# Two quantised FFN stages: three full tiles instead of four, weights quantised on GpSimd, inner values scaled on ScalarE and rounded in blocks of tokens

## The chip, the cores and the metric

One Trainium2 chip, one core of it. The metric is the device time of one execution in microseconds. The core's engines are named as in the profile: PE (TensorE), DVE (VectorE), ACT (ScalarE), POOL (GpSimd) and SP (the queue that issues most DMAs).

## The reference, cut to what matters

Four layers, each an attention and a feed-forward part with a gated residual, on x of 8 x 256 tokens with 128 features. The change touches the feed-forward parts of layers 1 and 2, and a few loads in that of layer 3 (a mixture of 32 experts).

```python
def _act_fake_quant(x, clip_factor):                    # layer 1
    scale = sigmoid(clip_factor) * max(abs(x)) / 127
    return clip(round(x / scale), -128, 127) * scale
def _weight_fake_quant(w):                              # one scale per row
    scale = max(abs(w), axis=1) / 127
    return clip(round(w / scale), -128, 127) * scale
# layer 1, I = 352
xq = _act_fake_quant(x, clip_x)
gate = xq @ _weight_fake_quant(w_gate).T
up = xq @ _weight_fake_quant(w_up).T
h = _act_fake_quant(silu(gate) * up, clip_down)
out = h @ _weight_fake_quant(w_down).T
# layer 2, F = 512: the same with unsigned 8-bit activations (0..255), one weight matrix w1,
# quantised biases, relu in place of silu(gate) * up
...
x = x + tanh(g_ffn[1]) * layer1_ffn(layernorm(x))
```

Two things set the order of the work: the scale of x is a maximum over all of x, and the scale of h a maximum over all of h, so nothing of the second matmul can start before the last value of h is there.

## The kernel before, in words

The program is written by hand: each engine has a list of functions, one per stage, and stages are parted by barriers over all five engines (`Seat.barrier`). Inside a stage, engines wait for one another's semaphores; `Seat.link` makes an engine wait for its own last instruction. PSUM has eight banks, which PE fills in turn; `take` and `fill` keep count of who empties which ("A" for ACT, "D" for DVE).

The 2,048 tokens lie as 16 blocks of 128 tokens; tokens are on the partitions until the transposes, and on the free axis after them. An FFN stage (`ffn_sp`, `ffn_pool`, `ffn_dve`, `ffn_pe`, `ffn_act`) runs so, with the lines of the profile:

1. SP loads the weights (L1331). DVE normalises X into Qf (`ln_dve`), takes the maximum of Qf (L1386) and hands it to POOL, which forms the maximum over the partitions (`partition_all_reduce`, L1352) and hands it back.
2. DVE quantises x, the first weights w1 and the second weights w2, one after the other: scale (L1393, L1401, L1406), add and subtract a large constant to round (L1360), clip into bf16 (L1361); for weights also the maxima and reciprocals (L1398 to L1405). A barrier follows.
3. PE transposes xq, w1q and w2q (L1501, L1504, L1508); ACT and DVE copy them out of PSUM (L1482 to L1487, `empty` with `FFN_T = "ADAD"`). `p.settle()` lets PE start only after all four copies.
4. The main loop over 4 blocks of 512 tokens and 4 tiles of inner values (4 x 88 in layer 1, 4 x 128 in layer 2): PE multiplies (L1515), ACT applies silu (L1555) or relu (L1559), DVE multiplies gate and up into hT (L1428, layer 1 alone) and takes the maximum of each tile of hT (L1434).
5. DVE reduces the maxima (L1436), POOL again forms the maximum over the partitions, DVE makes the scale and a diagonal matrix of output scales (L1448).
6. DVE scales, rounds and clips hT, tile by tile over all 2,048 tokens (L1451, L1360, L1361). A barrier follows.
7. PE multiplies ones by the diagonal matrix (a row of output scales on every partition, `orow`, L1521 to L1524, copied by DVE, L1456) and then hq by w2T (L1531); DVE multiplies each block by the row and adds it to X (L1466, L1468). In layer 2 the bias row is added to X first (L1460).

In layer 3, `moe_sp` sends for each expert k a list of 320 token numbers to 80 partitions (`tokens(k)`, L1774) into a ring of eight, which DVE compares in `look` (L2070).

Of the kernel before, what the change touches and what calls it, by code (L numbers as in the profile page):

```python
# [18 lines left out]
P = 128  # L19
# [121 lines left out]
def flamingo(nc, T, out):  # L141
    with ExitStack() as ctx:
# [1149 lines left out]
        class Quant:  # L1292
            def __init__(self, gated, fb, names, gate):
                self.gated, self.fb, self.names, self.gate = gated, fb, names, gate
                self.F = 4 * fb
                self.nw = 2 if gated else 1

        QUANTS = [Quant(True, 88, ("L1_ffn_w_gate", "L1_ffn_w_up", "L1_ffn_w_down"), 5),
                  Quant(False, P, ("L2_ffn_w1", None, "L2_ffn_w2"), 6)]
# [26 lines left out]
        all_ask, all_done = sem("all_ask"), sem("all_done")  # L1326

        def ffn_sp(s, Q, lay):
# [4 lines left out]
            for _ in range(4):  # L1333
                s.barrier()

        def ffn_loads(Q):
            fb = Q.fb
            lay = [(w1[0:fb, i], T[Q.names[i]].rearrange("(k p) d -> p k d", p=fb)) for i in range(Q.nw)]
# [7 lines left out]
        def ffn_pool(g, Q):  # L1346
            g.count("in", len(ffn_loads(Q)))
            g.link(g.eng.memset(top1[:, 1:2], 0.0))
            g.barrier()
            for k in range(2):  # L1350
                g.eng.wait_ge(all_ask, g.count("all"))
                g.eng.partition_all_reduce(top1[:, k:k + 1], top1[:, k:k + 1], P, bass.bass_isa.ReduceOp.max  # L1352
                                           ).then_inc(all_done, 1)
                g.barrier()
            g.barrier()

        def round_clip(v, src, dst, tmp, lo, hi):
# [15 lines left out]
        def everywhere(v, k):  # L1373

            v.eng.drain().then_inc(all_ask, 1)
            v.eng.wait_ge(all_done, v.count("all"))

        def ffn_dve(v, Q):
            d = v.eng
            fb, F, nw = Q.fb, Q.F, Q.nw  # L1380
# [6 lines left out]
            everywhere(v, 0)  # L1387
            if Q.gated:

                v.link(d.tensor_scalar(clip[:], clip[:], 1.0, None, ALU.add))  # L1390
                v.link(d.reciprocal(clip[:], clip[:]))
            act_scale(v, Q, 0)
# [15 lines left out]

            v.link(d.tensor_scalar(Sw, Sw, sx[0:fb, 0:1], None, ALU.mult))
            if not Q.gated:  # L1410

                v.link(d.reciprocal(iw1[:, 0], sw1[:, 0]))
                v.link(d.tensor_tensor(b1c[:], b1c[:], iw1[:, 0], ALU.mult))
                v.link(d.tensor_scalar(b1c[:], b1c[:], ROUND, ROUND, ALU.add, ALU.subtract))
                v.link(d.tensor_tensor(b1c[:], b1c[:], sw1[:, 0], ALU.mult))
            v.link(d.memset(most[:], 0.0))
            v.barrier()
            empty(v, "D", ffn_put_t(v, "D", Q), who=FFN_T)

            for c in range(4):  # L1420
                for k in range(4):
                    i = 4 * c + k
                    o = hT[0:fb, k, c * 512:(c + 1) * 512]
                    v.take("A", "D")
                    if Q.gated:
                        b = v.take("D", "D")
                        d.wait_ge(evac["A"], v.emptied["A"])
                        d.scalar_tensor_tensor(out=o, in0=bank[b][0:fb, :], scalar=sw1[0:fb, 1, k:k + 1],  # L1428
                                               in1=gact[0:fb, i % 2, :], op0=ALU.mult,
                                               op1=ALU.mult).then_inc(evac["D"], 1)  # L1430
                        d.wait_ge(evac["D"], v.emptied["D"])
                    else:
                        d.wait_ge(evac["A"], v.emptied["A"])
                    last = d.tensor_reduce(most[0:fb, i:i + 1], o, AX, ALU.max, **top)  # L1434
            v.link(last)
            v.link(d.tensor_reduce(top1[:, 1:2], most[:], AX, ALU.max))  # L1436
            everywhere(v, 1)
# [10 lines left out]
            v.link(d.tensor_scalar(diag[:, 0], ident[:], sw2[:, 0:1], g, ALU.mult, ALU.mult))  # L1448
            for k in range(4):
# [3 lines left out]
            v.barrier()  # L1453

            def rows_of(c, b):
                return d.tensor_copy(orow[:].rearrange("p a c -> p (a c)"), b[:, 0:2 * P])  # L1456
            empty(v, "D", rows_of, who="D")
            v.settle()
            if not Q.gated:
                v.link(d.tensor_tensor(X[:], X[:], bc(orow[:, 1].unsqueeze(1), [P, NT, D]), ALU.add))  # L1460
            v.settle()

            def add_rows(c, b):

                t = O[:, 4 * c:4 * c + 4, :]
                v.link(d.tensor_tensor(t, b.rearrange("p (t c) -> p t c", c=D),  # L1466
                                       bc(orow[:, 0].unsqueeze(1), [P, 4, D]), ALU.mult))
                return d.tensor_tensor(X[:, 4 * c:4 * c + 4, :], X[:, 4 * c:4 * c + 4, :], t, ALU.add)  # L1468
            empty(v, "D", add_rows, who="DDDD")
# [4 lines left out]
        def ffn_put_t(seat, me, Q):  # L1474

            fb = Q.fb
            cp = seat.eng.copy if me == "A" else seat.eng.tensor_copy

            def put(c, b):
# [3 lines left out]
                if c == 2:  # L1483
                    n = 4 * Q.nw * fb
                    return cp(w1T[:, 0:Q.nw, :, 0:fb].rearrange("p a k f -> p (a k) f"),
                              b[:, 0:n].rearrange("p (x f) -> p x f", f=fb))
                return cp(w2T[0:fb].rearrange("p k c -> p (k c)"), b[0:fb, 0:4 * P])  # L1487
            return put

        def ffn_pe(p, Q):  # L1490
            pe = p.eng
            fb, nw = Q.fb, Q.nw
            p.count("in", len(ffn_loads(Q)))
            p.barrier()
            p.barrier()
            p.settle()
            for c, w in enumerate(FFN_T):
                b = bank16[p.fill(w)]
                if c < 2:
                    for k in range(8):  # L1500
                        last = pe.transpose(b[:, k * P:(k + 1) * P], xq[:, 8 * c + k, :], identb[:, :])  # L1501
                elif c == 2:
                    for x in range(4 * nw):
                        last = pe.transpose(b[:, x * fb:(x + 1) * fb], w1q[0:fb, x // 4, x % 4, :],  # L1504
                                            identb[0:fb, 0:fb])
                else:
                    for k in range(4):
                        last = pe.transpose(b[0:fb, k * P:(k + 1) * P], w2q[:, k * fb:(k + 1) * fb], identb[:, :])  # L1508
                last.then_inc(full[w], 1)
            p.settle()  # L1510
            for c in range(4):
                for k in range(4):
                    for i, w in enumerate("AD" if Q.gated else "A"):
                        b = bank[p.fill(w)]
                        pe.matmul(b[0:fb, :], w1T[:, i, k, 0:fb], xqT[:, c * 512:(c + 1) * 512],  # L1515
                                  start=True, stop=True).then_inc(full[w], 1)
            p.barrier()
            p.settle()
            b = bank[p.fill("D")]
            for i in range(1 if Q.gated else 2):  # L1520
                last = pe.matmul(b[:, i * P:(i + 1) * P], ones[:, :], diag[:, i], start=True, stop=True,  # L1521
                                 skip_group_check=True)
            if Q.gated:
                last = pe.matmul(b[:, P:2 * P], ones[:, :], diag[:, 0], start=True, stop=True,  # L1524
                                 skip_group_check=True)
            last.then_inc(full["D"], 1)
            for c in range(4):
                b = bank[p.fill("D")]
                for t in range(4):
                    for k in range(4):  # L1530
                        last = pe.matmul(b[:, t * P:(t + 1) * P], hq[0:fb, k, (4 * c + t) * P:(4 * c + t + 1) * P],  # L1531
# [731 lines left out]
```

## Time and profile before

| what | us |
|---|---|
| median of 3 runs (lowest to highest) | 1911.79 (1910.23 to 1914.08) |
| the profiled execution | 1895.48 |
| its span, first to last instruction | 1893.7 |
| busy PE / DVE / ACT / POOL | 1307.7 / 1266.0 / 768.5 / 443.9 |
| layer 1 FFN, from the maximum of x to the last addition | 1157.87 to 1227.70 |
| layer 2 FFN, the same | 1418.84 to 1476.22 |

Times in the rows are microseconds from the span's start unless marked ns. The shares of the whole span say little here: the two FFN stages take 127.2 us together, and in them DVE is the engine that works while PE, ACT and POOL wait for it. How long an engine sat idle before an instruction, and what ended that, stands in square brackets at the end of a row of the timeline.

### The profile page before, as it was taken

What the parts mean: (1) busy time and instruction counts of PE and PEld (TensorE: products, weight loads), DVE (VectorE), ACT (ScalarE), POOL (GpSimd) and SP (SyncE); (2) the same over time, 40 slices, a digit from 0 to 9 for tenths busy, and PEclk for the clock granted to TensorE, in tenths of its full rate; (3) what the DMA queues carried; (4) which work ended last, traced back from release to release, by engine and by line L of the source; (5) the groups of instructions that cost most, each with busy time, mean ns of one, the idle gap of its engine ahead of it and who ended that gap; (6) DMA issues with size and microseconds to landing.
All of it is one profiled execution on the core that took longest, in us unless ns stands there. A gap on an engine that the chain in (4) does not pass through costs nothing. (4 is left out here: it accounts for less than half of the span.)

```text
span 1893.7 us, 31635 instructions
## 1 busy us (share of the span) xinstructions
PE 1307.7 (69%) x12111; PEld 902.8 (48%) x12112; DVE 1266.0 (67%) x2419; ACT 768.5 (41%) x1154; POOL 443.9 (23%) x620
## 2 busy tenths in 40 slices
PE   0788179999999991788888883339951488731483
PEld 0465156666666650455555551216641445411383
DVE  5565347777777767577777776847658767567554
ACT  1255237677776771233333322115532136610231
POOL 6343232222222201022222220043410210000263
PEclk9999579999999995899999996569985789965597
DMA  2243312222222212000000000022200132051464
GB/s 72 51 65 43 98 62 86 83 94 86 89 86 87 89 61 68 1 1 1 1 1 1 1 1 12 8 50 58 54 13 0 34 67 53 19 197 23 153 186 130
DMA packets 117272, 108.16 MB, mean 57 GB/s; under 512 B 44980, under 2 KB 102004, under 8 KB 116084
## 3 DMA queue, kind: packets, MB, share of 16 engines
q1 hardware_dynamic: 115076, 103.49, 20.0%
q0 software_dynamic: 2048, 2.65, 0.6%
q8 instruction: 99, 1.62, 0.4%
q14 instruction: 49, 0.40, 0.1%
HBM read 44.00 MB, written 8.71 MB: 28 GB/s over the span
## 5 line engine op out<-in xcount | busy, mean ns | idle before, releaser
L595 ACT ACTIVATE Pt<-bank 128x1024 f32<-128x1024 f32 (+1 forms) x384 | 366.1, 953 | 175.5 <-PE bank L539 173.8
L651 DVE TENSOR_REDUCE l0f_Mf<-bank 128x4 f32<-128x1024 f32 x192 | 234.6, 1222 | 107.6 <-PE bank L518 107.6
L559 PE MATMUL bank<-Pt,V 128*32 128x256 f32 (+1 forms) x3072 | 196.5, 375 | 10.6 <-POOL Pt L400 9.4
L1111 POOL TENSOR_TENSOR Psum<-Pt 128x512 f32<-128x512 f32 x64 | 82.3, 1285 | 308.6 <-ACT Pt L1230 308.6
L400 POOL TENSOR_SCALAR_AFFINE_SELECT Pt<-Pt 128x512 f32<-128x512 f32 x128 | 81.6, 637 | 172.7 <-ACT Pt L595 172.7
L559 PEld LDWEIGHTS bank<-Pt,V 128*32 128x32 f32 x3072 | 81.5, 111 | 81.9 <-issue 27.7
L1278 DVE RECIPROCAL st<-bank 128x256 f32<-128x256 f32 x64 | 112.0, 1749 | 6.8 <-PE bank L1191 6.7
L539 PE MATMUL bank<-l0f_QK 64*128 64x256 f32 x768 | 97.7, 333 | 19.3 <-DMA l0f_QK<-l0f_NMrow 18.8
L416 POOL CAST parts<-nodes 128x256 fp32r<-128x256 f32 x96 | 38.1, 397 | 305.7 <-PE bank L490 305.7
L1253 DVE TENSOR_TENSOR qk_lo<-bank,qk_hi 128x512 fp32r<-128x512 f32 x64 | 44.1, 689 | 96.9 <-ACT qk_hi L1222 96.9
L841 PE MATMUL bank<-ident,Qf 128*128 128x128 f32 x64 | 14.3, 416 | 127.4 <-SPq L243 78.9
L651 DVE TENSOR_REDUCE l2x_Mf<-bank 128x4 f32<-128x1024 f32 x64 | 76.9, 1221 | 32.3 <-PE bank L518 32.2
L1230 ACT ACTIVATE Pt<-bank 128x1024 f32<-128x1024 f32 x64 | 65.5, 1023 | 77.6 <-PE bank L1174 77.6
L539 PEld LDWEIGHTS bank<-l0f_QK 64*128 64x128 f32 x768 | 57.9, 187 | 72.5 <-ACT Pt L595 34.0
L1186 PE MATMUL bank<-Pt,V 128*64 128x256 f32 x512 | 70.3, 395 | 19.6 <-DVE AnT L1280 19.6
L1222 ACT CAST qk_hi<-bank 128x512 fp32r<-128x512 f32 x64 | 37.5, 587 | 111.2 <-PE bank L1130 111.1
L518 PE MATMUL bank<-l0f_QK 63*128 63x256 f32 x768 | 78.5, 283 | 5.8 <-DVE l0f_Mf L651 5.8
L1812 POOL DMA_INDIRECT xg<-s_rows,sloti x32 | 30.2, 943 | 213.6 <-DVE sloti L2076 205.7
L1257 DVE TENSOR_REDUCE Mx<-bank 128x4 f32<-128x1024 f32 x64 | 77.8, 1216 | 1.0 <-PE bank L1149 1.0
L599 ACT COPY OT<-bank 128x512 f32<-128x512 f32 x96 | 56.3, 586 | 52.8 <-PE bank L559 52.8
L841 PEld LDWEIGHTS bank<-ident,Qf 128*128 128x128 f32 x64 | 12.9, 224 | 128.5 <-SPq L243 79.7
L418 POOL TENSOR_TENSOR parts<-nodes,parts 128x256 fp32r<-128x256 f32 x96 | 70.1, 731 | 7.7
(375 smaller groups left out, 3181.2 us busy)
## 6 DMA issues: line engine op xcount, KB each, us to landing
l0f_QK<-l0f_Z SPq DMA_DIRECT2D x288, 128.0 KB, 2.4
l2x_QK<-l2x_Z SPq DMA_DIRECT2D x96, 128.0 KB
V<-in_L_experts SPq DMA_DIRECT2D x8, 960.0 KB, 13.9
Wg<-in_L_experts SPq DMA_DIRECT2D x8, 960.0 KB, 8.3
l0x_QK<-l0x_Z SPq DMA_DIRECT2D x48, 128.0 KB
tokB<-s_cand SPq DMA_DIRECT2D x32, 100.0 KB, 4.2
s_y_even<-in_c_zero SPq DMA_DIRECT2D x1, 2048.0 KB, 10.2
s_y_odd<-in_c_zero SPq DMA_DIRECT2D x1, 2048.0 KB, 15.9
```

The costliest lines, as they stand in the source:

```text
L400: e.affine_select(diagonal, diagonal, [[0, 2], [0, 2], [1, P]], ALU.is_ge, 0.0, base=0, channel_multiplier=-1).then_inc(L.kept, 1)
L418: e.tensor_tensor(lo, node, hi.bitcast(F32), ALU.subtract).then_inc(L.parts_in, 1)
L518: last = pe.matmul(bank[L.first(j) + x][:, t * S:t * S + w], L.QK[rs, u % L.ring, j, 0, t * P:(t + 1) * P], L.QK[rs, u % L.ring, j, 1, 0:w ...
L539: last = pe.matmul(bank[2 + x][:, t * S:t * S + S - q0], L.QK[rs, u % L.ring, j, 1, t * P:(t + 1) * P], L.QK[rs, u % L.ring, j, 0, q0:S], ...
L559: last = pe.matmul(bank[4][32 * x:32 * x + 32, o + q0:o + S], Va[:, 2 * n + k, 4 * j + x, :], Pp[:, (f + x // 2) % 4, x % 2, k * S:k * S + ...
L595: act.activation(Pp[:, g % 4, :, 0:w], banks[:, 2:4, 0:w], ACT.Exp, scale=L.scale).then_inc(exp_done, 1)
L651: d.tensor_reduce(m, A.rearrange("p h (t k) -> p h t k", t=2), AX, ALU.max).then_inc(max_done, 1)
L1111: e.tensor_tensor(Psum[:, q % 2], Pp[:, q % 4, :, 0:S], Pp[:, q % 4, :, S:2 * S], ALU.add).then_inc(key_sum, 1)
L1186: pe.matmul(y[64 * x:64 * x + 64, 0:S], Vr[:, u % 8, k, 2 * j + x, :], Pp[:, g % 4, x, k * S:(k + 1) * S], start=(k == 0), stop=(k == 1), ...
L1230: act.activation(Pp[:, g % 4], banks[:, 2:4, :], ACT.Exp, scale=float(DH1) ** -0.5).then_inc(l1_exp, 1)
L1257: d.tensor_reduce(m[:, :, 2 * j:2 * j + 2].rearrange("p t h -> p h t"), banks[:, 0:2, :].rearrange("p h (t k) -> p h t k", t=2), AX, ALU.m ...
L1278: d.reciprocal(st1[:], y[:, S:2 * S]).then_inc(pair_done, 1)
```

## The change

Layer 1 has three tiles of 128, 128 and 96 inner values instead of four of 88 (layer 2 keeps four of 128); the missing rows of the third tile are filled by POOL. POOL, no longer DVE, scales, rounds and clips w1 and w2, once DVE has their scales (`w_scaled`). DVE quantises x in four blocks of tokens with one instruction less per block, and PE waits for blocks (`x_quant`) and for weights (`w_quant`) in place of a barrier. The maxima of hT are taken once per block of 512 tokens, over all tiles. ACT scales hT and adds the rounding constant, a block of tokens at a time (`h_scaled`); DVE subtracts the constant and clips in two instructions (`quantise`), and between these it adds finished blocks to X (`add_rows`). Two of the stage's four barriers go. In layer 3 `tokens` loads two experts' lists at once.

```diff
-        QUANTS = [Quant(True, 88, ("L1_ffn_w_gate", "L1_ffn_w_up", "L1_ffn_w_down"), 5),
+        QUANTS = [Quant(0, True, (P, P, 96), ("L1_ffn_w_gate", "L1_ffn_w_up", "L1_ffn_w_down"), 5),
...
         def ffn_pool(g, Q):
...
+                g.link(e.memset(w1[last:P, :, 2, :], 1.0))
+                g.link(e.memset(hT[last:P, 2, :], 0.0))
+                g.link(e.memset(w2q[:, Q.F:Q.nk * P], 0.0))
...
+            everywhere_pool(0)
+            e.wait_ge(w_scaled, Q.i + 1)
+            W, Wq = w1[:, 0:Q.nw, 0:Q.nk, :], w1q[:, 0:Q.nw, 0:Q.nk, :]
+            for i in range(Q.nw):
+                for k in range(Q.nk):
+                    o = w1[:, i, k, :]
+                    g.link(e.tensor_scalar(o, o, iw1[:, i, k:k + 1], ROUND, ALU.mult, ALU.add))
+            for i in range(Q.nw):
+                g.link(e.tensor_scalar(W[:, i], W[:, i], ROUND, -128.0, ALU.subtract, ALU.max))
+                last = e.tensor_scalar(Wq[:, i], W[:, i], 127.0, None, ALU.min)
+                if i < Q.nw - 1:
+                    g.link(last)
+            last.then_inc(w_quant, 1)
+            o = w2[:, 0:Q.F]
+            g.link(e.tensor_scalar(o, o, sw2[:, 1:2], ROUND, ALU.mult, ALU.add))
+            g.link(e.tensor_scalar(o, o, ROUND, -128.0, ALU.subtract, ALU.max))
+            e.tensor_scalar(w2q[:, 0:Q.F], o, 127.0, None, ALU.min).then_inc(w_quant, 1)
+            everywhere_pool(1)
             g.barrier()
...
-            v.link(d.tensor_scalar(O[:], Qf[:], sx[:, 1:2], None, ALU.mult))
-            round_clip(v, O[:], xq[:], O[:], lo, hi)
...
+            for c in range(4):
+                x, o = Qf[:, 4 * c:4 * c + 4], O[:, 4 * c:4 * c + 4]
+                v.link(d.tensor_scalar(o, x, sx[:, 1:2], ROUND, ALU.mult, ALU.add))
+                v.link(d.tensor_scalar(o, o, ROUND, lo, ALU.subtract, ALU.max))
+                d.tensor_scalar(xq[:, 4 * c:4 * c + 4], o, hi, None, ALU.min).then_inc(x_quant, 1)
...
-                    last = d.tensor_reduce(most[0:fb, i:i + 1], o, AX, ALU.max, **top)
+                last = d.tensor_reduce(most[:, c:c + 1], hT[:, 0:nk, c * 512:(c + 1) * 512], mybir.AxisListType.XY,
+                                       ALU.max, **top)
...
-            for k in range(4):
-                h = hT[0:fb, k]
-                v.link(d.tensor_scalar(h, h, sx[0:fb, 3:4], None, ALU.mult))
-                round_clip(v, h, hq[0:fb, k], h, lo, hi)
-            v.barrier()
...
+            def quantise(c):
+                h, o = hT[:, 0:nk, c * 512:(c + 1) * 512], hq[:, 0:nk, c * 512:(c + 1) * 512]
+                d.wait_ge(h_scaled, 4 * Q.i + c + 1)
+                v.link(d.tensor_scalar(h, h, ROUND, lo, ALU.subtract, ALU.max))
+                d.tensor_scalar(o, h, hi, None, ALU.min).then_inc(h_quant, 1)
...
+            quantise(0)
             empty(v, "D", rows_of, who="D")
             v.settle()
+            quantise(1)
+            add_rows(0)
+            quantise(2)
+            add_rows(1)
+            quantise(3)
...
+            add_rows(2)
+            add_rows(3)
...
 def ffn_pe(p, Q):
...
+                            pe.wait_ge(x_quant, 6 * Q.i + 2 * c + k // 4 + 1)
...
+                    pe.wait_ge(w_quant, 2 * Q.i + 1)
...
+                    pe.wait_ge(w_quant, 2 * Q.i + 2)
...
+                pe.wait_ge(h_quant, 4 * Q.i + c + 1)
...
 def ffn_act(a, Q):
...
+            act.wait_ge(x_quant, 6 * Q.i + 6)
+            for c in range(4):
+                h = hT[:, 0:Q.nk, c * 512:(c + 1) * 512]
+                act.activation(h, h, ACT.Copy, bias=ROUND, scale=sx[:, 3:4]).then_inc(h_scaled, 1)
...
-            for k in range(8, E):
-
-                e.wait_ge(m_same, k - 7)
+            for k in range(8, E, 2):
+
+                e.wait_ge(m_same, k - 6)
                 tokens(k)
```

On POOL, from the last instruction of layer 1's attention (`Psum`, L1111) to the first of layer 2's (`rest`, L361), the kernel before has these rows; `top1` holds the maximum that is formed over the partitions, and an ISA row without operands changes the set of functions that POOL has loaded (the profile calls it MODIFY_POOL_CONFIG).

```order
L1111 TENSOR_TENSOR Psum<-Pt 128x512 [waits l1_pv,l1_exp] x62
L1348 MEMSET top1 128x1 [waits stage_done]
L1352 ISA [waits pool_chain]
L1352 ISA top1<-top1 128x1 [waits all_ask,stage_done] x2
L361 MEMSET rest 128x512 [waits stage_done]
```

In the changed kernel, from the first maximum of that stage to its second (the tiles are w1 and w2 with their quantised forms w1q and w2q, and iw1 and sw2 hold the reciprocal scales):

```order
L1375 ISA
L1375 TENSOR_SCALAR w1<-w1,iw1 128x128 [waits w_scaled]
L1375 TENSOR_SCALAR w1<-w1,iw1 128x128 [waits pool_chain] x5
L1377 TENSOR_SCALAR w1<-w1 128x384 [waits pool_chain]
L1378 TENSOR_SCALAR w1q<-w1 128x384 [waits pool_chain]
L1377 TENSOR_SCALAR w1<-w1 128x384 [waits pool_chain]
L1378 TENSOR_SCALAR w1q<-w1 128x384 [waits pool_chain]
L1383 TENSOR_SCALAR w2<-w2,sw2 128x352
L1384 TENSOR_SCALAR w2<-w2 128x352 [waits pool_chain]
L1385 TENSOR_SCALAR w2q<-w2 128x352 [waits pool_chain]
L1367 ISA
L1367 ISA top1<-top1 128x1 [waits all_ask]
```

Thirteen TENSOR_SCALAR and two changes of the loaded set now stand between the two maxima, where nothing stood.

On DVE, in layer 1 between the diagonal matrix of output scales and the additions to X, the kernel before has four times three instructions over 2,048 tokens and then the row of scales (from the last three on):

```order
L1451 TENSOR_SCALAR hT<-hT,sx 88x2048 [waits dve_chain]
L1360 TENSOR_SCALAR hT<-hT 88x2048 [waits dve_chain]
L1361 TENSOR_SCALAR hq<-hT 88x2048 [waits dve_chain]
L1456 COPY orow<-bank 128x256 [waits dve_chain,full_dve,stage_done]
L1466 TENSOR_TENSOR O<-bank,orow 128x512 [waits evac_dve,evac_act,full_dve]
L1468 TENSOR_TENSOR X<-X,O 128x512 [waits dve_chain]
```

In the changed kernel, from the diagonal matrix to the first block's addition to X:

```order
L1474 TENSOR_SCALAR diag<-ident,sw2,gates 128x128 [waits dve_chain]
L1479 TENSOR_SCALAR hT<-hT 128x3x512 [waits h_scaled]
L1480 TENSOR_SCALAR hq<-hT 128x3x512 [waits dve_chain]
L1483 COPY orow<-bank 128x256 [waits full_dve]
L1479 TENSOR_SCALAR hT<-hT 128x3x512 [waits h_scaled,evac_dve,evac_act]
L1480 TENSOR_SCALAR hq<-hT 128x3x512 [waits dve_chain]
L1491 TENSOR_TENSOR O<-bank,orow 128x512 [waits full_dve]
L1492 TENSOR_TENSOR X<-X,O 128x512 [waits dve_chain]
```

The scaling of hT has left DVE, each remaining pair waits for ACT's block (`h_scaled`), and the additions to X, which stood behind all of hq, now stand between the pairs.

## Rows read from the trace of the kernel before

**Rows 1.** Lines, 1157 to 1228: instructions xcount, busy, mean ns, idle before

```profile
L1428 DVE SCALAR_TENSOR_TENSOR hT<-bank,sw,gact 88x512 f32<-88x512 f32 x16 | 11.8, 737 | 2.9 <-PE bank L1515 2.9
L1434 DVE TENSOR_REDUCE most<-hT 88x1 f32<-88x512 f32 x16 | 10.9, 682 | 0.6
L1555 ACT ACTIVATE gact<-bank,sw 88x512 f32<-88x512 f32 x16 | 10.8, 682 | 9.4 <-DVE hT L1428 9.4
...
L1451 DVE TENSOR_SCALAR hT<-hT,sx 88x2048 f32<-88x2048 f32 x4 | 5.1, 1282 | 0.1
L1360 DVE TENSOR_SCALAR hT<-hT 88x2048 f32<-88x2048 f32 x4 | 4.9, 1222 | 0.1
L1361 DVE TENSOR_SCALAR hq<-hT 88x2048 bf16<-88x2048 f32 x4 | 4.9, 1222 | 0.1
...
L1466 DVE TENSOR_TENSOR O<-bank,orow 128x512 f32<-128x512 f32 x4 | 2.8, 692 | 2.1 <-PE bank L1531 2.1
...
L1508 PE MATMUL bank<-identb,w2q 128*88 128x128 bf16 x4 | 0.6, 315 | 0.0
...
L1456 DVE COPY orow<-bank 128x256 f32<-128x256 f32 x1 | 0.4, 425 | 1.4 <-PE bank L1524 1.4
L1487 DVE COPY w2T<-bank 88x512 bf16<-88x512 bf16 x1 | 0.4, 421 | 0.3 <-PE bank L1508 0.3
```

**Rows 2.** Timeline, layer 1 FFN: start, duration, engine, line, idle before

```profile
1160.43 0.38 POOL L1352 PARTITION_ALL_REDUCE top<-top  x1 [14.16 <-DVEq L1375]
...
1175.97 0.22 PEld L1515 LDWEIGHTS bank<-xqT,w1T 128*88 128x88 bf16 x2 [0.75 <-ACT w1T L1485]
...
1178.82 0.75 DVE L1428 SCALAR_TENSOR_TENSOR hT<-bank,sw,gact 88x512 f32<-88x512 f32 x1 [2.92 <-PE bank L1515]
...
1200.94 0.17 DVE L1436 TENSOR_REDUCE top<-most 128x1 f32<-128x16 f32 x1
```

**Rows 3.** Timeline, 1410 to 1482, layer 2 FFN

```profile
1421.38 0.38 POOL L1352 PARTITION_ALL_REDUCE top<-top  x1 [14.13 <-DVEq L1375]
...
1435.93 0.14 PEld L1515 LDWEIGHTS bank<-xqT,w1T 128*128 128x128 bf16 x2 [0.80 <-ACT w1T L1485]
```

**Rows 4.** Lines, 1418 to 1477, layer 2 FFN, shapes apart

```profile
L1386 DVE TENSOR_REDUCE top<-Qf 128x1 f32<-128x2048 f32 x1 | 2.3, 2286 | 0.1
...
L1456 DVE COPY orow<-bank 128x256 f32<-128x256 f32 x1 | 0.4, 425 | 1.4 <-PE bank L1521 1.4
```

**Rows 5.** Lines, DVE, shapes apart: 512 values

```profile
L1360 DVE TENSOR_SCALAR w<-w 128x512 f32<-128x512 f32 x2 | 0.9, 427 | 0.1
```

**Rows 6.** Timeline, POOL, 20 to 40 and 1195 to 1265

```profile
33.99 1.03 POOL L748 TENSOR_TENSOR tB<-ctxS,rope 128x512 f32<-128x512 f32 x1 [6.83 <-issue]
...
1236.98 5.72 POOL L351 CAST l2x_QK<-l2x_rowk 128x2048 fp32r<-128x2048 f32 x3 [7.96 <-DMA l2x_rowk<-in_c_rows]
...
1252.24 7.13 POOL L1598 TENSOR_SCALAR padr<-padi 16x2048 fp32r<-16x2048 int32 x1 [7.64 <-issue]
```

**Rows 7.** One line, L1352: ns min/median/max, first and last start

```profile
L1352 POOLq MODIFY_POOL_CONFIG  x4: 11/11/11, 1146.7 to 1407.7; - x4
```

**Rows 8.** Lines, POOL, whole span, shapes apart

```profile
L400 POOL TENSOR_SCALAR_AFFINE_SELECT Pt<-Pt 128x512 f32<-128x512 f32 x128 | 81.6, 637 | 172.7 <-ACT Pt L595 172.7
...
L351 POOL CAST l2x_QK<-l2x_rowk 128x2048 fp32r<-128x2048 f32 x6 | 11.5, 1950 | 14.6 <-DMA l2x_rowk<-in_c_rows 14.6
...
L362 POOL COPY V<-rest 128x256 f32<-128x256 f32 x3 | 1.9, 617 | 0.2
...
L1348 POOL MEMSET top<- 128x1 f32 x2 | 0.2, 98 | 22.8 <-PEq L243 22.8
```

**Rows 9.** One line, L328

```profile
L328 DVE TENSOR_SCALAR Qf<-X,st x112: 333/343/2015, 222.5 to 1672.7; 128x128 f32<-128x128 f32 x112
```

**Rows 10.** Lines, ACT, whole span, shapes apart

```profile
L356 ACT CAST l2x_QK<-l2x_rowk 128x2048 fp32r<-128x2048 f32 x6 | 11.0, 1894 | 5.8 <-DMA l2x_rowk<-in_c_rows 5.8
```

**Rows 11.** One tile, tokB

```profile
DMA to landing us min/median/max: 2.5/4.2/7.8
```

More of the change, by code:

```diff
@@ L1332, in ffn_sp @@
             s.count("in", len(lay))
-            for _ in range(4):
+            for _ in range(2):
                 s.barrier()
         def ffn_loads(Q):
-            fb = Q.fb
-            lay = [(w1[0:fb, i], T[Q.names[i]].rearrange("(k p) d -> p k d", p=fb)) for i in range(Q.nw)]
+            lay = []
+            for i in range(Q.nw):
+                whole = sum(f == P for f in Q.tiles)
+                lay.append((w1[:, i, 0:whole], T[Q.names[i]][0:whole * P].rearrange("(k p) d -> p k d", p=P)))
+                if Q.gated:
+                    lay.append((w1[0:Q.tiles[2], i, 2], T[Q.names[i]][whole * P:Q.F]))
             lay.append((w2[:, 0:Q.F], T[Q.names[2]]))
@@ L1386, in ffn_dve @@
             v.link(d.tensor_reduce(top1[:, 0:1], flat(Qf), AX, ALU.max, **top))
-            everywhere(v, 0)
+            d.drain().then_inc(all_ask, 1)
+            least = 0.0 if Q.gated else 1e-8
+            Sw, Iw = sw1[:, 0:nw, 0:nk], iw1[:, 0:nw, 0:nk]
+            for i in range(nw):
+                last = d.tensor_reduce(sw1[:, i, 0:nk], w1[:, i, 0:nk], AX, ALU.max, apply_absolute_value=True)
+            v.link(last)
+            v.link(d.tensor_reduce(sw2[:, 0:1], w2[:, 0:F], AX, ALU.max, apply_absolute_value=True))
+            d.tensor_scalar(Sw, Sw, least, 1.0 / 127.0, ALU.max, ALU.mult)
+            v.link(d.tensor_scalar(sw2[:, 0:1], sw2[:, 0:1], least, 1.0 / 127.0, ALU.max, ALU.mult))
+            d.reciprocal(Iw, Sw)
+            v.link(d.reciprocal(sw2[:, 1:2], sw2[:, 0:1]))
+            d.drain().then_inc(w_scaled, 1)
             if Q.gated:
@@ L1410, in ffn_dve @@
+            v.link(d.tensor_scalar(Sw, Sw, sx[:, 0:1], None, ALU.mult))
             if not Q.gated:
-                v.link(d.reciprocal(iw1[:, 0], sw1[:, 0]))
-                v.link(d.tensor_tensor(b1c[:], b1c[:], iw1[:, 0], ALU.mult))
+                v.link(d.reciprocal(iw1[:, 1], sw1[:, 0]))
+                v.link(d.tensor_tensor(b1c[:], b1c[:], iw1[:, 1], ALU.mult))
                 v.link(d.tensor_scalar(b1c[:], b1c[:], ROUND, ROUND, ALU.add, ALU.subtract))
                 v.link(d.tensor_tensor(b1c[:], b1c[:], sw1[:, 0], ALU.mult))
-            v.link(d.memset(most[:], 0.0))
@@ L1527, in ffn_pe @@
             for c in range(4):
+                pe.wait_ge(h_quant, 4 * Q.i + c + 1)
                 b = bank[p.fill("D")]
                 for t in range(4):
-                    for k in range(4):
-                        last = pe.matmul(b[:, t * P:(t + 1) * P], hq[0:fb, k, (4 * c + t) * P:(4 * c + t + 1) * P],
-                                         w2T[0:fb, k, :], start=(k == 0), stop=(k == 3), skip_group_check=True)
+                    for k in range(nk):
+                        f = Q.tiles[k]
+                        last = pe.matmul(b[:, t * P:(t + 1) * P], hq[0:f, k, (4 * c + t) * P:(4 * c + t + 1) * P],
+                                         w2T[0:f, k, :], start=(k == 0), stop=(k == nk - 1), skip_group_check=True)
                 last.then_inc(full["D"], 1)
@@ L1734, in flamingo @@
         m_best, m_cand, m_token = sem("m_best"), sem("m_cand"), sem("m_token")
-        m_tok = [sem(f"m_tokens{i}") for i in range(8)]
+        m_tok = [sem(f"m_tokens{i}") for i in range(4)]
         m_same, m_found, m_index, m_row = sem("m_same"), sem("m_found"), sem("m_index"), sem("m_row")
```

149 lines of the change are left out of this document (66 added, 83 removed).

## The prediction

> **What bounds the kernel now.** I read the lines of the two feed-forward stretches first, then their timelines, then POOL's rows, since the change gives POOL work there. In layer 1's stretch the lines show DVE as the engine that works: the sixteen products of gate and up and the sixteen maxima take 11.8 and 10.9 us [rows 1], one after the other, from 1178.82 to 1200.94 [rows 2], and ACT, ready after 0.68 us, waits for DVE in each round [rows 1]. Scaling, rounding and clipping hT are twelve more DVE instructions of 1.28, 1.22 and 1.22 us [rows 1], with no other engine at work. Only then come PE's last products, for which DVE waits 1.4 and 2.1 us [rows 1]. Layer 2 has the same shape. So a microsecond taken from DVE there is a microsecond of the kernel, until another engine is late.
>
> **The sum, part by part.** It is made against the profiled execution's own time, 1895.5 us (span 1893.7); the median of the runs shown is 1911.8, 0.9% more. I take the difference as one in microseconds and set it off against the median.
>
> *Main loop, layer 1.* Twelve rounds in place of sixteen, and one maximum per block of 512 tokens over 3 x 512 values. By 0.68 us for 512 values [rows 1] and 2.29 for 2,048 [rows 4] a maximum over 1,536 takes about 1.75. In a block the first two products follow each other (0.74 each); the third needs the buffer that the first one frees and ACT's 0.68 behind it, so it starts about 1.62 and ends 2.36 into the block. With the maximum that is 4.15, four times 16.6, against 22.1: 5.5 us gained. PE and ACT fill up during the maximum.
>
> *Main loop, layer 2.* ACT's relu sets the pace and DVE's maxima lie beside it. Only the last one is bare: now over 2,048 values, 2.29 in place of 0.68: 1.6 us lost.
>
> *End of layer 1.* Gone are twelve DVE instructions, 4 x (1.28 + 1.22 + 1.22) and 0.03 between each two, 15.3 us, and DVE's waits for PE, 3.5 us [rows 1], which the next quantise covers. New: DVE first waits for ACT's block of 1,536 values, three quarters of ACT's 1.89 us for 2,048 [rows 10], 1.4 and about 0.15 of handover; then eight instructions over 1,536 values, between 0.43 for 512 [rows 5] and 1.22 for 2,048 [rows 1], 0.96 each, with gaps 7.9. ACT's other blocks (1.4 us) lie beside DVE's pairs (1.9 us). PE's product of a block lies beside an addition to X of two times 0.69 us. 18.8 less 9.5: 9.3 gained.
>
> *End of layer 2.* Gone 15.3 and 1.4 of waiting [rows 4]; new 1.89 and 0.15 for ACT's first block and eight of 1.22 with gaps, 10.0. 16.7 less 12.1: 4.6 gained.
>
> Together 5.5 - 1.6 + 9.3 + 4.6 = 17.8 us.
>
> *The weights on POOL.* This part can cost. Where POOL goes over to TENSOR_SCALAR or TENSOR_TENSOR after other functions, it stands idle with nothing to wait for: 6.83 us before L748, 7.64 before L1598, behind the change of its loaded set [rows 6]. The same change ahead of the maximum over partitions costs nothing now: issued at 1146.7 [rows 7], it is over long before the maximum at 1160.43, which follows DVE's request at once [rows 2]; so the load does not wait for the first call. In the changed kernel a change of set stands right behind the first maximum. That ends at 1160.81, POOL can begin at 1160.81 + 7.2 = 1168.0, whatever DVE does; DVE's scales for the weights are ready some 5 us earlier: from 1160.2 on, three maxima over 384, 384 and 352 values (0.56, 0.56 and 0.52 by the 0.68 for 512) and four small instructions, 2.6 us with gaps.
>
> Then thirteen instructions in layer 1. Those with two operations cover 6 x 128 + 2 x 384 + 2 x 352 = 2,240 values a partition, the three with one 1,120. The one TENSOR_SCALAR that POOL has takes 7.13 us for 2,048 values, 3.48 ns each [rows 6]; it reads int32 on 16 partitions. The other bound is a cast, 1.95 us for 2,048, 0.95 ns each; a select with one comparison takes 637 ns for 512, 1.24 each [rows 8]. I take 3.48 for two operations, the only row of this instruction, and 1.24 for one, the nearest single pass. The start of each costs 0.10 (the 98 ns of a memset of one value) and 0.06 of linking (0.2 us idle before three copies) [rows 8]: 2.1. So 7.8 + 1.4 + 2.1 = 11.3, and w2 is ready at 1179.3. Behind it: transposes of w2 (four took 0.6) and DVE's copy (0.42) [rows 1], 1.1 with handovers, since PE waits for all four copies. The first product starts at 1180.4, against 1175.97 [rows 2]: 4.4 lost. DVE's own quantising of x is no longer in the way: four blocks of three instructions of 0.43 [rows 5], the first 0.06 longer for its scale (as 1.28 against 1.22 [rows 1]), with gaps 5.8 us from about 1163.7; its two copies would end near 1171.3.
>
> In layer 2 the first maximum ends at 1421.76 [rows 3], POOL begins at 1429.0; 2,048 values at 3.48, 1,024 at 1.24 and nine starts make 9.8; 1438.8 and 1.1 give 1439.9 against 1435.93 [rows 3]: 4.0 lost.
>
> Bounds for both: at 0.95 throughout, layer 1 starts at 1174.4 and layer 2 at 1434.4, 3.1 gained; at 3.48 throughout 1182.9 and 1442.2, 13.2 lost. POOL's second change of set, after 1179.3, is over by 1186.5, some 13 us before DVE asks for the second maximum (about 1200), and in layer 2 likewise, beside relu. The three memsets at the stage's start, some 2.6 us at a value per nanosecond, delay the first load to about 1149.4 and its end to 1157: still before 1160.43.
>
> *The token lists.* 16 loads of double size in place of 32. A load lands 4.2 us after its issue, 7.8 at most [rows 11]; even twice that stays inside the ring's lead of several experts. I take 0 and allow 1.5 us either way for the traffic beside the weight loads.
>
> Sum: 17.8 - 8.4 = 9.4 us gained; 1911.8 - 9.4 = 1902.4 us.
>
> **Rivals.** *POOL is quick.* If a TENSOR_SCALAR of two operations is one pass like the cast, the gain is 17.8 + 3.1 = 20.9: 1890.9 us. For it: casts and selects run near 1 ns a value [rows 8]; against it: the only row of the instruction. The Trainium skill (GPSIMD Engine Reference, Engine selection) puts GpSimd at about VectorE's line rate for elementwise work with one input; by that rule the time would be this rival's, and the trace agrees for the cast, not for the TENSOR_SCALAR (3.48 ns).
>
> *POOL is slower than its row.* That row used 16 partitions and constants; here it is 128 partitions and a scale for each. By the terms above the two starts of the main loops move by -9.2 + 6.43 x rate (ns), which eats the 17.8 at 4.2 ns; at 5.2, half as much again as the row, 24.2 are lost and the kernel is 6.4 slower: 1918.2 us. Against it: partitions work side by side in every other POOL row.
>
> *The load is hidden.* If POOL could begin when DVE's scales are ready (1162.8, and 1423.4 in layer 2 by the same steps), the starts would be 1175.2 and 1434.3, a gain of 20.2: 1891.6 us. But then POOL would run beside DVE's quantising of x. While POOL's three casts ran from 1236.98 to 1242.70 [rows 6], DVE's L328 stretched from 343 to as much as 2,015 ns [rows 9], the length of one cast. The Trainium skill (SBUF — State Buffer, Who interferes with whom) has GpSimd and a VectorE tensor_scalar in its two-port mode lock one another out for a whole instruction. The trace agrees in this row. Taking turns with twelve instructions of 0.45 would cost up to 5.2 a layer and leave 9.8, near the forecast. So this rival needs the load hidden and the turns not taken.
>
> **How the numbers follow.** Forecast 0.60, quick POOL 0.22, hidden load 0.05, slower POOL 0.09; 0.04 for a change that moves nothing because a term above is mis-sized. The forecast's own range, from 3.48 throughout with the token loads against it to a rate midway to the cast's, is 1897 to 1909. To hold 8 in 10 the range takes in the quick POOL as well: 1890 to 1909. About 0.2%, 3.8 us, is what a measurement of this kernel tells from no change. Faster by more: the quick and hidden cases and most of the forecast, 0.77; within it: the forecast's upper end, 0.14; slower: 0.09.
>
> **What would show it.** Right: POOL idle for some 7 us between the first maximum and its first TENSOR_SCALAR; PE's first main-loop product later than before in both layers, released by DVE's copy of w2T or by POOL; a main loop of about 16.6 us in layer 1; in layer 1 about 15.6 us from the diagonal matrix to the last addition to X. Wrong: POOL's TENSOR_SCALAR of 384 values near 0.5 us (quick) or above 1.9 us (slow) in place of 1.3; DVE waiting for ACT's second to fourth block; a second maximum over partitions that comes long after DVE's request.

## The result and the profile after

The changed kernel takes 1904.47 us (median of 20 runs) against 1913.25 for the kernel before: ratio 0.9958, 95% interval 0.9944 to 0.9971, which is 8.0 us less (5.5 to 10.7). The forecast was 1902.4, and 9.4 us less.

The two profiled spans say nothing of this: 1893.7 us before, 1893.8 after. So I cut each profile at five marks in each FFN stage: the start of the maximum of x, the first weight load of the main loop, the reduction of the maxima of hT, the end of the diagonal matrix of output scales and the end of the last addition to X.

| us | before | after | gain | forecast |
|---|---|---|---|---|
| layer 1: maximum of x to main loop | 18.10 | 23.14 | -5.0 | -4.4 |
| layer 1: main loop | 24.97 | 19.22 | 5.7 | 5.5 |
| layer 1: diagonal matrix to last addition | 24.93 | 17.42 | 7.5 | 9.3 |
| layer 2: maximum of x to main loop | 17.09 | 21.20 | -4.1 | -4.0 |
| layer 2: main loop | 12.29 | 13.88 | -1.6 | -1.6 |
| layer 2: diagonal matrix to last addition | 25.07 | 19.89 | 5.2 | 4.6 |
| both stages, first mark to last | 127.2 | 119.5 | 7.7 | 9.4 |

The stages hold what the median shows: 7.7 us lie inside its interval. So do the 9.4 forecast, and only the stages tell the two apart. The rows of layer 1 after, from the timeline (start, duration, engine, line; idle before in brackets), to be laid beside [rows 2]:

```profile
1151.06 2.29 DVE L1407 TENSOR_REDUCE top<-Qf 128x1 f32<-128x2048 f32 x1
1153.63 0.38 POOL L1367 PARTITION_ALL_REDUCE top<-top  x1 [11.74 <-DVEq L1408]
...
1161.23 2.83 POOL L1375 TENSOR_SCALAR w<-w,iw 128x128 f32<-128x128 f32 x6 [7.22 <-issue]
...
1164.15 1.55 POOL L1377 TENSOR_SCALAR w<-w 128x384 f32<-128x384 f32 x1
1165.78 1.19 POOL L1378 TENSOR_SCALAR w1q<-w 128x384 bf16<-128x384 f32 x1
...
1169.90 0.56 POOL L1383 TENSOR_SCALAR w<-w,sw 128x352 f32<-128x352 f32 x1
...
1173.26 0.48 PE L1545 MATMUL bank<-identb,w2q 128*128 128x128 bf16 x3 [2.52 <-POOL w2q L1385]
...
1174.20 0.14 PEld L1553 LDWEIGHTS bank<-xqT,w1T 128*128 128x128 bf16 x2 [0.73 <-issue]
...
1177.00 1.41 DVE L1451 SCALAR_TENSOR_TENSOR hT<-bank,sw,gact 128x512 f32<-128x512 f32 x2 [2.86 <-PE bank L1553]
...
1193.42 0.16 DVE L1461 TENSOR_REDUCE top<-most 128x1 f32<-128x4 f32 x1
...
1195.26 5.97 ACT L1598 ACTIVATE hT<-hT,sx 128x1536 f32<-128x1536 f32 x4 [4.51 <-DVE diag L1474]
...
1196.86 1.23 DVE L1479 TENSOR_SCALAR hT<-hT 128x1536 f32<-128x1536 f32 x1 [1.64 <-ACT hT L1598]
...
1211.96 0.69 DVE L1492 TENSOR_TENSOR X<-X,O 128x512 f32<-128x512 f32 x1
```

POOL is done with the first maximum at 1154.01, and DVE's scales for the weights are there at 1155.95; until 1161.23 POOL has nothing more to wait for, and stands. The change of its set is issued right behind the maximum, in layer 1 and again in layer 2 (its line, with the first and the last start):

```profile
L1375 POOLq MODIFY_POOL_CONFIG  x4: 83/83/83, 1154.0 to 1410.4; - x4
```

Then POOL's thirteen instructions run until PE may transpose w2 (1173.26), and the main loop starts with that. From the first product on, DVE is quicker than before: 16.42 us from 1177.00 to 1193.42, against 22.12. The same marks in layer 2, beside [rows 3]:

```profile
1407.44 2.29 DVE L1407 TENSOR_REDUCE top<-Qf 128x1 f32<-128x2048 f32 x1
...
1417.41 1.94 POOL L1375 TENSOR_SCALAR w<-w,iw 128x128 f32<-128x128 f32 x4 [7.03 <-issue]
...
1427.52 0.58 PE L1545 MATMUL bank<-identb,w2q 128*128 128x128 bf16 x4 [3.80 <-POOL w2q L1385]
...
1428.64 0.14 PEld L1553 LDWEIGHTS bank<-xqT,w1T 128*128 128x128 bf16 x2 [0.80 <-issue]
...
1442.52 0.16 DVE L1461 TENSOR_REDUCE top<-most 128x1 f32<-128x4 f32 x1
...
1464.63 0.69 DVE L1492 TENSOR_TENSOR X<-X,O 128x512 f32<-128x512 f32 x1
```

Why are the spans equal, then? Behind layer 2's FFN lie 417.5 us in the first profile of before and 428.5 in that of after. The rest nearly cancels: in these two profiles the changed kernel comes to layer 1's maximum of x 6.8 us earlier and takes 3.7 more between the two stages. All profiles here reach that maximum between 1151.1 and 1166.9 us, and the two of the kernel before differ by 5 us between the stages. The 11 us are lost in layer 3's expert loop. Here are some 510 of its products by windows; the columns are the stretch, its length, the busy time of PE, weight loads, DVE, ACT and POOL with their instructions, PE's granted clock, DMA share and GB/s. The kernel before, in the profile that the prediction was made from:

```profile
1800.00:1870.00 70.00, 59.21 (x507) 56.59 (x506) 37.26 (x170) 23.36 (x90) 45.59 (x49) 0.98 0.46 135
```

The changed kernel:

```profile
1788.70:1870.00 81.30, 70.52 (x505) 67.88 (x505) 36.20 (x169) 23.39 (x90) 45.94 (x49) 0.81 0.38 116
```

The kernel before in a second profile (the run is told below):

```profile
1800.00:1882.00 82.00, 67.93 (x517) 65.82 (x516) 37.34 (x173) 23.67 (x94) 46.41 (x50) 0.88 0.39 119
```

The same work takes 70 us at a mean granted clock of 0.98 of the full 2.4 GHz and 81 at 0.81, in a mixture with 1.2 GHz. In the changed kernel the 27.3 us from 1801.4 on, all at 2.4 GHz, hold 201 products, and the 27.4 behind them, all at 1.2 GHz, hold 111. PE was as busy before the clock fell as after (23.3 and 23.5 us). The mean clock does not give the length by itself, as 0.88 and 0.81 go with nearly the same. The runs below decide whether the change has a part in the fall.

### The profile page after: what moved, and what is told of

Read it like the earlier page. It is cut to its first block and busy times, and to the rows that moved or that the text cites. A ratio compares the mean times of both kernels' runs of the same rounds, so it can differ in the third digit from the quotient of the medians.

```text
span 1893.8 us, 31556 instructions
## 1 busy us (share of the span) xinstructions
PE 1315.0 (69%) x12085; PEld 908.0 (48%) x12085; DVE 1241.9 (66%) x2388; ACT 780.1 (41%) x1158; POOL 467.0 (25%) x645
## 3 DMA queue, kind: packets, MB, share of 16 engines
q0 software_dynamic: 2048, 2.65, 0.6%
## 5 line engine op out<-in xcount | busy, mean ns | idle before, releaser
L1111 POOL TENSOR_TENSOR Psum<-Pt 128x512 f32<-128x512 f32 x64 | 82.0, 1282 | 307.1 <-ACT Pt L1230 307.1
```

The lines of the kernel that those rows point to most:

```text
L1111: e.tensor_tensor(Psum[:, q % 2], Pp[:, q % 4, :, 0:S], Pp[:, q % 4, :, S:2 * S], ALU.add).then_inc(key_sum, 1)
```

## Experiments

**The two kernels once more.** Both unchanged, for second profiles.

> The changed kernel once more, unchanged. The two profiled spans were equal (1893.7 and 1893.8 us) although the medians differ by 8.8 us: in the changed kernel's profile the two FFN stages are 8.2 and -0.5 us shorter (61.6 for 69.8, 57.9 for 57.4), but the expert loop of layer 3 is 11 us longer, with a granted clock of 0.50 for some 28 us in its middle. Theory A (the clock falls there in some executions of any of the kernels): the FFN stages come out at 61.6 and 57.9 within 0.3 us again, the expert loop is free to differ by 10 us from one profile to the next, ratio 0.995 to 0.997. Theory B (the paired token lists cause the fall): the loop shows the 0.50 stretch again and takes some 105 us from the last routing step to the end.

> The kernel before once more, for a second profile of it. In its first profile 417.5 us lie behind layer 2's FFN; in all five profiles with the paired token lists it is 428.5 to 430.9, with stretches of a granted clock of 0.50 in the expert loop. Theory A (the first profile was an exception: the clock falls in the expert loop of the kernel before too): 425 to 432 us behind layer 2's FFN now, a span of 1902 to 1912. Theory B (the paired lists make the clock fall): 416 to 420 us again, span near 1894.

After again: ratio 0.9938 (0.9918 to 0.9959), a little under the 0.995 expected, with an interval that overlaps the first one; the stages take 61.3 and 57.5 us, and 430.5 us lie behind layer 2's FFN, which both theories allow. Before again: the stages take 69.8 and 57.4 us, and 428.8 us lie behind them, the third row above. So the first profile of before was the exception, and theory A holds in both runs: a clock that falls in the expert loop belongs to both kernels. In all ten later profiles 428.5 us or more lie behind layer 2's FFN. What makes the clock fall there was not looked into.

**The token lists alone**, in the kernel before:

```diff
-                e.dma_start(tokB[:, k % 8], T["s_cand"][k:k + 1].to_broadcast([CAP, 4 * CAP])).then_inc(m_tok[k % 8], 16)
...
+                e.dma_start(tokB[:, k % 8:k % 8 + 2].rearrange("p a c -> p (a c)"),
+                            T["s_cand"][k:k + 2].rearrange("a c -> (a c)").unsqueeze(0).to_broadcast([CAP, 8 * CAP])
+                            ).then_inc(m_tok[k % 8 // 2], 16)
```

> The kernel before with the paired token lists alone. Theory A (the lists change nothing that is measured): ratio 0.9985 to 1.0015, and the stretch behind layer 2's FFN is as long as in the second profile of the kernel before. Theory B (the pairs leave PE short of work and its clock falls): 428 to 431 us behind layer 2's FFN and a ratio of 1.005 or more.

Ratio 1.0013 (0.9993 to 1.0033), and 428.6 us behind layer 2's FFN, as in the second profile of before (428.8): theory A. The interval does not exclude a cost of up to 6 us, but the stretch in which it would lie is no longer.

**Weights on DVE again**, in three passes behind its blocks of x, all else as changed:

```diff
+                v.link(d.tensor_tensor(W[:, i], W[:, i], bc(Iw[:, i].unsqueeze(2), [P, nk, D]), ALU.mult))
+                v.link(d.tensor_scalar(W[:, i], W[:, i], ROUND, ROUND, ALU.add, ALU.subtract))
+                d.tensor_scalar(Wq[:, i], W[:, i], -128.0, 127.0, ALU.max, ALU.min).then_inc(w_part, 1)
```

> All of the change but its move of the weights to POOL: DVE scales, rounds and clips w1 and w2 in three passes as before, right behind its blocks of x. Theory A (POOL's load and POOL's work set the start of the main loops): the first product comes about 16.8 us after the maximum of x begins in layer 1, for 23.2, and about 16.2 in layer 2, for 21.2; 11 us are gained over the changed kernel, ratio to the kernel before about 0.9895. Theory B (the late start is made up later, or something else sets it): ratio near 0.996 as in the changed kernel.

Ratio 0.9905 (0.9880 to 0.9931); the main loops start 16.0 and 15.2 us behind the maximum of x, and the two stages take 106.1 us in place of 119.5, so theory A holds. DVE's whole quantising of the weights in layer 1 lasts from 1171.01 to 1174.67, 3.7 us; POOL needed 7.2 for the change of set and 11.9 for the work. So in the stages the move to POOL alone costs 13 us, more than the change as a whole gains. The timings bear it out against the kernel before: 21 us less in the stages, 18 (13 to 23) less in the whole.

**Weights on ACT**, in two passes without the clip:

```diff
+                    last = act.activation(o, o, ACT.Copy, bias=ROUND, scale=iw1[:, i, k:k + 1])
...
+            act.activation(w1q[:, 0:Q.nw, 0:Q.nk, :], w1[:, 0:Q.nw, 0:Q.nk, :], ACT.Copy, bias=-ROUND).then_inc(w_quant, 1)
```

> As the changed kernel, but ScalarE quantises the weights (scale and rounding constant in one pass, the constant subtracted in a second into bf16; no clip, since a weight over its scale is at most 127). Theory A (weights off both POOL and DVE leave x as the last): ACT needs about 3.9 us from the scales on, which lies beside DVE's x; first product about 13.3 us after the maximum of x begins in layer 1 and about 13 in layer 2; 18 us gained over the changed kernel, ratio about 0.986. Theory B (start made up later): ratio near 0.996.

Ratio 0.9873 (0.9851 to 0.9896), the two stages 100.8 us, 18.7 less than in the changed kernel: theory A. The timeline of layer 1:

```profile
1160.47 2.29 DVE L1391 TENSOR_REDUCE top<-Qf 128x1 f32<-128x2048 f32 x1
...
1165.50 1.86 ACT L1567 ACTIVATE w<-w,iw 128x128 f32<-128x128 f32 x6 [9.01 <-DVEq L1404]
...
1167.27 0.57 ACT L1569 ACTIVATE w<-w,sw 128x352 f32<-128x352 f32 x1
...
1168.62 0.48 ACT L1571 ACTIVATE w2q<-w 128x352 bf16<-128x352 f32 x1
...
1171.29 0.43 DVE L1415 TENSOR_SCALAR xq<-O 128x512 bf16<-128x512 f32 x1
...
1173.91 0.13 PEld L1537 LDWEIGHTS bank<-xqT,w1T 128*128 128x128 bf16 x2 [0.83 <-ACT w1T L1505]
```

ACT, idle for 9 us before, is done at 1169.10, while DVE is at its third block of x. Now x is last, and the loop starts 13.4 us behind the maximum. Not all of the 18.7 us is the change of engine: the clip is left out as well. POOL without the clip and with mostly quick operations (tried below) takes 107.3 us for the two stages, 6.5 more than ACT.

**POOL without the clip.**

```diff
-                g.link(e.tensor_scalar(W[:, i], W[:, i], ROUND, -128.0, ALU.subtract, ALU.max))
-                last = e.tensor_scalar(Wq[:, i], W[:, i], 127.0, None, ALU.min)
...
+            last = e.tensor_scalar(Wq[:, 0], W[:, 0], ROUND, None, ALU.subtract)
...
+                last = e.tensor_scalar(Wq[:, 1], W[:, 1], ROUND, 1.0, ALU.subtract, ALU.mult)
```

> POOL quantises the weights in two passes in place of three: the clip is left out (a weight over its scale is at most 127). The second pass is a subtraction alone for the first w1 matrix, for w2 and in layer 2, and a subtraction and a multiplication by 1 for the second w1 matrix of layer 1. In the changed kernel's trace POOL's multiply-add over 352 values took 0.56 us, subtract-max 1.40 and min 1.09. Theory A (maximum and minimum are the dear operations): the new passes take 0.45 to 0.55 us over 384 values, POOL's work shrinks from 11.9 to about 5.2 us in layer 1, 12 us are gained over the changed kernel in both layers, ratio about 0.9895. Theory B (constants in place of a scale per partition, or the second pass as such, are dear): the subtraction takes 1.18 and the pair 1.52 us over 384 values, 8.6 us are gained, ratio about 0.991.

Ratio 0.9911 (0.9894 to 0.9928), the two stages 110.9 us: theory B's 8.6 us, and its durations. POOL's timeline:

```profile
1171.47 1.21 POOL L1376 TENSOR_SCALAR w1q<-w 128x384 bf16<-128x384 f32 x1
1172.76 1.51 POOL L1379 TENSOR_SCALAR w1q<-w 128x384 bf16<-128x384 f32 x1
1174.26 0.56 POOL L1382 TENSOR_SCALAR w<-w,sw 128x352 f32<-128x352 f32 x1
1174.90 1.09 POOL L1383 TENSOR_SCALAR w2q<-w 128x352 bf16<-128x352 f32 x1
```

A subtraction alone costs what a minimum alone cost, and with a multiplication what it cost with a maximum. So maximum and minimum are not what is dear. Theory B left open what is.

**Three other forms of POOL's second pass**: column times and constant plus; column minus; constant times and constant plus.

```diff
+            last = e.tensor_scalar(Wq[:, 0], W[:, 0], most[:, 8:9], -ROUND, ALU.mult, ALU.add)
...
+                last = e.tensor_scalar(Wq[:, 1], W[:, 1], most[:, 9:10], None, ALU.subtract)
...
+            e.tensor_scalar(w2q[:, 0:Q.F], o, 1.0, -ROUND, ALU.mult, ALU.add).then_inc(w_quant, 1)
```

> Two passes on POOL as in the run without the clip, with three other forms of the second pass, each into bf16: for the first w1 matrix a multiplication by a column of ones and the addition of a constant (the form of the first pass), for the second one in layer 1 the subtraction of a column alone, for w2 a multiplication by a constant 1 and the addition of a constant. Known by now: first pass (column, then constant) 0.56 us over 352 values; subtract, or min, of one constant 1.09; subtract and maximum, or subtract and multiplication, of two constants 1.40 to 1.51 over 352 to 384 values. Theory A (an operand that is a constant is dear in the first place, a column is cheap): 0.6 us over 384 for the first form, 0.6 or less for the second, 1.4 over 352 for the third. Theory B (multiply-add is the cheap pair, whatever its operands): 0.6, 1.2 and 0.56. Theory C (a second pass into bf16 is dear): none of them under 1.0.

```profile
1178.92 0.59 POOL L1378 TENSOR_SCALAR w1q<-w,most 128x384 bf16<-128x384 f32 x1
1179.60 1.26 POOL L1381 TENSOR_SCALAR w1q<-w,most 128x384 bf16<-128x384 f32 x1
1180.85 0.56 POOL L1384 TENSOR_SCALAR w<-w,sw 128x352 f32<-128x352 f32 x1
1181.49 0.48 POOL L1385 TENSOR_SCALAR w2q<-w 128x352 bf16<-128x352 f32 x1
```

Theory B holds: multiply-add is the quick pair, with columns and with constants, into f32 and into bf16; every other operation tried takes 2 to 3 times as long. A multiplication or an addition alone was not tried, so it stays open whether the pair is quick or whether subtraction, minimum and maximum are slow. The two stages take 107.3 us.

**No first maximum over the partitions**, so no change of set ahead of the weights. The kernel leaves out the common scale of x, and only its times are read:

```diff
-            everywhere_pool(0)
...
-            d.wait_ge(all_done, v.count("all"))
             act_scale(v, Q, 0)
```

> The changed kernel without the first maximum over the partitions: each partition scales x by its own maximum, so POOL needs no change of its set ahead of the weights and can start when DVE's scales are ready, 5 us earlier in layer 1 and 5.5 in layer 2. Theory A (POOL and DVE work side by side): the first product comes some 18 us after the maximum of x begins in layer 1 (for 23) and 15.6 in layer 2 (for 21). Theory B (the two take turns, as DVE's normalisation and POOL's casts do at the start of layer 2's attention): DVE's twelve instructions on x, 0.43 to 0.48 us each without company, stretch to POOL's 0.5 to 1.5 us; x is ready only some 16 us after the maximum begins, and the first product comes at 19 to 20 us in layer 1 and 17 to 18 in layer 2.

The main loops start 18.0 and 16.5 us behind the maximum of x, 5.1 and 4.7 earlier than in the changed kernel. That is the price of the change of set; in layer 1 the other 2 us of its 7 lie beside DVE's scales for the weights. POOL and DVE side by side in layer 1:

```profile
1171.59 0.48 DVE L1427 TENSOR_SCALAR xq<-O 128x512 bf16<-128x512 f32 x1
...
1172.90 1.58 POOL L1376 TENSOR_SCALAR w<-w 128x384 f32<-128x384 f32 x1
1173.13 0.60 DVE L1427 TENSOR_SCALAR xq<-O 128x512 bf16<-128x512 f32 x1
1173.65 0.47 DVE L1425 TENSOR_SCALAR O<-Qf,sx 128x512 f32<-128x512 f32 x1
...
1175.31 0.76 DVE L1425 TENSOR_SCALAR O<-Qf,sx 128x512 f32<-128x512 f32 x1
```

DVE's twelve instructions (three for each block of x; three for the whole of x before, so not one less) stretch to at most 0.76 us and take 6.6, where they take 5.4 without POOL. Two of them begin and end inside POOL's 1.58, so the two engines do not take turns. Theory A holds in layer 1. In layer 2 DVE's twelve stretch to at most 0.80 us and take 7.1, and the start lies between the two theories, since POOL's own work grew from 10.0 to 10.7 us and is what PE waits for.

**hT and hq by blocks of tokens.**

```diff
-        hT = sb("hT", [P, 4, B * S], scope=s3)
-        hq = sb("hq", [P, 4, B * S], BF16, scope=s3)
+        hT = sb("hT", [P, 4, 4, 512], scope=s3)
+        hq = sb("hq", [P, 4, 4, 512], BF16, scope=s3)
...
-                h, o = hT[:, 0:nk, c * 512:(c + 1) * 512], hq[:, 0:nk, c * 512:(c + 1) * 512]
+                h, o = hT[:, c, 0:nk, :], hq[:, c, 0:nk, :]
```

> The changed kernel with hT and hq stored by blocks of tokens, so that a block of 3 x 512 inner values lies in one piece (4 x 512 in layer 2). DVE's rounding and clipping of 1,536 values took 1.22 us, as long as 2,048 values, for the 0.96 that I had estimated. Theory A (three rows apart cost it): 0.95 to 1.0 us each in layer 1 now, and 15.5 us from the diagonal matrix to the last addition to X in place of 17.4. Theory B (the number of values costs it, or company on the memory): 1.22 again, and 17.4 us.

From the lines of layer 1's FFN (instructions xcount, busy, mean ns, idle before) of the changed kernel:

```profile
L1480 DVE TENSOR_SCALAR hq<-hT 128x1536 bf16<-128x1536 f32 x4 | 4.9, 1225 | 0.1
L1479 DVE TENSOR_SCALAR hT<-hT 128x1536 f32<-128x1536 f32 x4 | 4.9, 1222 | 1.7 <-ACT hT L1598 1.6
```

The same lines with the blocks in one piece:

```profile
L1480 DVE TENSOR_SCALAR hq<-hT 128x1536 bf16<-128x1536 f32 x4 | 3.8, 960 | 0.1
L1479 DVE TENSOR_SCALAR hT<-hT 128x1536 f32<-128x1536 f32 x4 | 3.8, 956 | 1.7 <-ACT hT L1598 1.6
```

In one piece 1,536 values take 0.96 us; as three rows apart they take what 2,048 take, and layer 1's end shrinks from 17.42 to 15.32 us: theory A. The Trainium skill (Vector Engine (DVE) Microarchitecture Reference, 5.1 Performance modes) says that in the mode that reads one tensor through two ports the outermost dimension is split between them, and that the first port takes the larger half of an odd count. Two rows of three on one port are as long as two of four, and the trace agrees: 1.22 us for both.

**ACT for the weights and hT by blocks together.**

> ScalarE quantises the weights, and hT and hq are stored by blocks of tokens: the two edits together. Theory A (both act on stretches that follow each other): layer 1's FFN takes 51.8 - 2.1 = 49.7 us from the maximum of x to the last addition, layer 2's 49.0, together 28.5 us less than in the kernel before, ratio 0.984 to 0.988. Theory B (part of the gain is taken back by what follows): the two FFN stages as said, but a ratio of 0.990 or more.

Ratio 0.9857 (0.9837 to 0.9878), 27 us less than before; the stages take 49.7 and 49.0 us, 98.8 together for 127.2: theory A. This version beats both kernels: what was gained in the stages is found in the whole.

## Why the prediction was nearly right

- *Main loop, layer 1:* forecast 16.6 us from the first product of gate and up to the reduction, measured 16.42; a maximum over 1,536 values took 1.75, as worked out. *Layer 2:* 1.6 lost, as forecast.
- *End of layer 1:* this term was mis-sized. Of the 9.3 us forecast 7.5 came. The eight DVE instructions took 1.22 us, not the 0.96 interpolated from [rows 1, 5]: the rows for 512 and 2,048 values were of even or single pieces, and three pieces cost as much as four. The run by blocks gave 0.96, and an end of 15.3 us for the forecast 15.6.
- *End of layer 2:* 5.2 gained for 4.6. Instructions that need nothing of the one ahead start about 0.1 us before it ends (L1483 at 1449.90, L1480 until 1449.99), some six times; I had put a gap there.
- *The change of set:* POOL stood 7.22 and 7.03 us behind the first maximum, for 7.2 forecast, and its removal brought 5.1 and 4.7 us. The second one cost nothing: POOL's second maximum began 0.3 us behind the reduction of the maxima.
- *POOL's work:* 11.9 and 10.0 us for 11.3 and 9.8, which is luck: the parts were wrong and made up for each other. In layer 1 the seven multiply-adds took 3.4 us (forecast, with starts, 5.0), the three subtract-maximum 4.45 (4.4), the three minima 3.45 (1.9). One row of an instruction [rows 6] was the price of one of its operations, not of all.
- *Token lists:* 0 forecast, and no cost found; the run could not exclude 6 us in the whole.
- *POOL is quick* is false of the change and true of one pair of operations. By the rule of the Trainium skill (GPSIMD Engine Reference, 4.1 Engine selection) GpSimd is near VectorE's rate with one input. The trace agrees for multiply-add beside DVE's maximum: 0.56 us for 352 values and 0.70 for 512 add 0.9 ns a value, DVE's maximum 1.05 [rows 1, 4]. It does not agree beside DVE's own TENSOR_SCALAR, which adds 0.52 [rows 1, 5], nor for POOL's subtraction, minimum and the pairs with them, 1.09 us and more for 352.
- *POOL is slower than its row* fell with POOL's work as forecast.
- *The load is hidden* fell in the changed kernel by the 7 us. Its second condition I had judged wrongly: from DVE's L328 at 2,015 ns [rows 9] I put up to 5.2 us a layer for turns, and the run without the first maximum showed 1.2 in layer 1 and 1.7 in layer 2. The Trainium skill (SBUF — State Buffer, Who interferes with whom) has GpSimd and VectorE in its two-port mode lock one another out for a whole instruction. Beside POOL's TENSOR_SCALAR that did not happen, and the measurement decides.
- *The whole:* of the 16 us between the profiled execution and the median, which I took for a difference in microseconds, 11 were an expert loop with a clock of 0.98; it was that much shorter than in the second profile of before. The other 5 were not traced.

What it cost to give POOL the weights at all I did not set against the other places: DVE needs 3.7 us for them in layer 1, and on ACT, without the clip, they cost nothing that shows.

## What to carry to other kernels

Before work is moved to an idle engine, ask which idle engine is ready at that point: POOL was idle, and 7 us away behind a change of its set; ACT was idle and ready. Price an operation by a row of that operation, in that shape: multiply-add and minimum on POOL differ by a factor of two, and three rows on DVE cost four. Where profiled spans and medians disagree, cut the profile into stages and take a second profile of the kernel before: one of them may have a stretch at another clock.

## What the runs showed of the hardware

- POOL's TENSOR_SCALAR, one pass over 352 values on 128 partitions: multiply-add 0.48 to 0.56 us, one subtraction or minimum 1.09, subtraction with maximum 1.40; over 384 values, subtraction with multiplication 1.51, subtraction of a constant 1.21, of a column 1.26.
- DVE's TENSOR_SCALAR on f32: 0.96 us over 1,536 values in one piece, 1.22 over three pieces of 512, 1.22 over four.
- DVE and POOL both on TENSOR_SCALAR: DVE's 0.43 to 0.49 us became up to 0.76 in layer 1 and 0.80 in layer 2, and POOL's work in layer 2 went from 10.0 to 10.7 us.
- POOL behind a change of its set: 7.2 and 7.0 us from one instruction to the next; a change issued 15 to 20 us ahead of its first use cost nothing.
